# Cross-attention: the weighted sums issued two tiles at a time, and 128-column bf16 stationaries

## The chip, the cores and the metric

The kernel runs on one core of one Trainium2 chip, in one launch. The metric is the device time of an execution in microseconds; of the kernel before, three runs took 1100.05 us (median), 1098.34 and 1100.95 us.

## The reference

For 32 sequences of 56 rows of width 128, a cross-attention over 1500 context rows each is followed by a small mixture-of-experts layer. The change touches the cross-attention alone:

```python
q = relu(layernorm(x) @ Wq + bq); k = relu(ctx @ Wk + bk); v = relu(ctx @ Wv + bv)   # 16 heads of 8
attn = softmax(einsum('bhqd,bhkd->bhqk', q, k) / sqrt(8))
y = einsum('bhqk,bhkd->bhqd', attn, v)
x = x + relu(y.reshape(32, 56, 128) @ Wo + bo)
x = x + ffn(layernorm(x))        # rmsnorm, 4-head attention, 8 experts of which 2 count; not changed
```

## The kernel before

A sequence's 1500 context rows come as three chunks of 500, so 32 sequences make 96 chunks, and a chunk is one step. Six steps (two sequences) are written out as k = 0 to 5 and form one turn of the loop; a "batch" below is one sequence, three steps, so k and k + 3 do the same for neighbouring sequences. A chunk has four tiles of 125 context rows.

To keep fp32 precision with bf16 matmuls, keys and queries are each cut into three bf16 parts; six products of parts for two heads lie stacked on 96 partitions of `k_stack`, with three more rows (96 to 98) that subtract the row maximum. So each of the eight head pairs needs one matmul per tile.

Each engine has its own program, written out in order, and semaphores tie them. In a step, TensorE works on several chunks at once:

- `max_scores` (line 683): for the chunk four ahead, per head pair, one bf16 matmul of 112 query columns against 500 keys into one of two banks. VectorE reduces each bank to row maxima (line 443); a pair may start when the pair two before has been reduced.
- `keys` (715) for the chunk six ahead and `values` (725) for the chunk five ahead, in fp32. ScalarE (393, 397) and GpSimd (337 to 341) cut the keys into parts, DMAs stack them, and VectorE takes the values (526, 530).
- `scores` (666): for the present chunk, per tile, eight bf16 matmuls in two halves of four. A score matmul loads 125 key columns as the stationary operand and streams 112 query columns. A half goes into one of three banks, and waits until ScalarE has taken the exponentials (373) of the half three before.
- `pv` (699): the weighted sums of one tile, fp32, with 25 or 17 value columns as stationary, in column groups of 32 of the array. Six groups, each as two matmuls, so twelve per tile; four groups run beside each other, then two. The probabilities have three buffers, one per tile.
- once per batch: `max_rows` (744, in k = 2 and 5) writes the maxima as rows through eight small matmuls, also in a column group of 32, and ScalarE copies them into `q_turn` (405), for which the first scores of the next batch wait. `y_turn` (759, 762), VectorE's normalisation (464, 474) and `y_back` (771) belong to k = 0 and 3, `out_proj` (779) and VectorE's layer-norm statistics (486 to 516) to k = 1 and 4.

TensorE's order in a step, before: scores 0, max 0, pv 3 of the chunk before, max 1, scores 1, out_proj, max 2, pv 0, max 3, keys, max 4, values, max 5, scores 2, y_turn, max 6, pv 1, max_rows, scores 3, max 7, pv 2, y_back.

Of the kernel before, what the change touches and what calls it, by code (L numbers as in the profile page):

```python
# [27 lines left out]
PQ = 2 * SQ  # L28
CH = 500
TK = 125  # L30
NT = CH // TK
CPB = SK // CH
NCH = B * CPB
# [12 lines left out]
EPS_LN, EPS_RMS = 1e-5, 1e-6  # L46


GROUPS = [(0, 3, 0, 0, 0), (3, 3, 1, 0, 25), (6, 3, 2, 0, 50), (9, 3, 3, 0, 75),
          (12, 2, 0, 3 * SQ, 100), (14, 2, 1, 3 * SQ, 117)]  # L50
VW = 134
# [36 lines left out]
def cross_attention(nc, ins, t):  # L88
# [8 lines left out]
    with ExitStack() as ctx:  # L97
# [10 lines left out]
        k32 = sb("k32", [D, 2, CH])  # L108
        k_res = sb("k_res", [D, CH])
        kp = sb("kp", [D, 3, 3, CH], BF16)  # L110
        probs = sb("probs", [128, 3, H * SQ])
        q_max = sb("q_max", [ROWS, 2, HP * PQ], BF16)
        max_part = sb("max_part", [PQ, 2, HP, CPB])
        neg_max = sb("neg_max", [PQ, HP])
        max_res = sb("max_res", [PQ, HP])
# [40 lines left out]
        ident = sem("ident_ready")  # L156
        ones_ready = sem("ones_ready")
        ones_spread = sem("ones_spread")
        var_done = sem("var_done")
        std_done = sem("std_done")  # L160
        xn_done = sem("xn_done")
# [65 lines left out]
        def _(sp):  # L227
# [12 lines left out]
            def step(i, k):  # L240
                if isinstance(i, int) and i < 0 and k >= 2:
                    sp.wait_ge(q_zero, 3)
                    sp.wait_ge(q_ready, G)
                    sp.wait_ge(q_cut, G)
                    for j in range(3 * (k - 2), 3 * (k - 1)):
                        stack_q(j // 2, j % 2, slice(B_FIRST, B), q_rest_stacked)
                load_ctx(i, k + 6)
                n = at(i, k + 5)
                if isinstance(n, int) and 1 <= n < PERIOD:
                    sp.wait_ge(ones_ready, 1)  # L250
                    sp.dma_start(t.k_stack[SHIFT:DEEP, n, :, :], t.k_stack[SHIFT:DEEP, 0, :, :])\
                        .then_inc(ones_spread, 16)
                if there(n):
                    wait(sp, scores_done, 2 * NT * (n - 5))
                    sp.wait_ge(kcut_ready, n + 1)
                    for s in range(NSLOT):
                        sp.dma_start(t.k_stack[s:ROWS:NSLOT, (k + 5) % PERIOD, :, :],
                                     kp[:, (k + 5) % 3, K_PART[s], :]).then_inc(stack_loaded[(k + 5) % PERIOD], 16)


# [47 lines left out]
        def _(g):  # L308
# [8 lines left out]

            g.memset(t.k_stack[SHIFT:DEEP, 0, :, :].bitcast(U32), TWO_ONES).then_inc(ones_ready, 1)
            g.wait_ge(ones_ready, 1)
            for c in range(2):  # L320
                z = t.q_stack[:, 4 * c:4 * c + 4, :, B_FIRST:B, :].rearrange("p g h b q -> p (g h) (b q)")
                g.memset(z.bitcast(U32), 0).then_inc(q_zero, 1)
                g.wait_ge(q_zero, 2 + c)

            def step(i, k):
# [18 lines left out]
                if k % 3 == 0 and there(b, B):  # L344
                    if isinstance(b, int) and b in (0, 2):
                        g.wait_ge(q_stacked if b == 0 else q_rest_stacked, 16 * 2 * NSLOT)
                    g.tensor_copy(grid(q_max[:, kb % 2, :]), q_rows(b)).then_inc(qmax_ready, 1)
                b, kb = 2 * i + k // 3 + 1, k // 3 + 1
                if k % 3 == 1 and there(b, B):
                    g.tensor_copy(grid(t.q_turn[0:ROWS, kb % 2, :]), q_rows(b)).then_inc(qturn_ready, 1)  # L350
# [14 lines left out]
        def _(a):  # L365
            def exp(i, k, tile, half):
                n = at(i, k)
                if there(n):
                    j = 2 * NT * k + 2 * tile + half
                    a.wait_ge(scores_done, 2 * NT * n + 2 * tile + half + 1)  # L370
                    if half == 0:
                        wait(a, pv_done, NT * n + tile - 2)
                    a.activation(probs[0:TK, (NT * k + tile) % 3, HALF * half:HALF * (half + 1)],  # L373
                                 s_bank[j % 3][0:TK, 0:HALF], ACT.Exp, scale=SCALE).then_inc(probs_ready, 1)

            def turn_back(i, k):
# [61 lines left out]
        def _(v):  # L438
# [196 lines left out]
            v.tensor_tensor(t.const_row[:, :], ps[4][:, 0:D], bo_row[:, :], ALU.add).then_inc(row_ready, 1)  # L635
            for c in range(1, G):
                cut(c)

            step(-1, 0)
            steps(v, step)  # L640
# [8 lines left out]
        def _(pe):  # L649
            def scores(i, k, tile):  # L650

                n = at(i, k)
                if not there(n):
                    return
                if k % 3 == 0 and tile == 0:
                    b = 2 * i + k // 3
                    if isinstance(b, int) and b == 0:
                        pe.wait_ge(ones_spread, 16 * (PERIOD - 1))
                    pe.wait_ge(qturn_ready, b + 1)
                    pe.wait_ge(shift_ready, 2 * (b + 1))  # L660
                for half in range(2):
                    j = 2 * NT * k + 2 * tile + half
                    wait(pe, probs_ready, 2 * NT * n + 2 * tile + half - 2)
                    for p in range(4):
                        g = 4 * half + p
                        m = pe.matmul(s_bank[j % 3][0:TK, PQ * p:PQ * (p + 1)],  # L666
                                      t.k_stack[0:DEEP, k % PERIOD, g, TK * tile:TK * (tile + 1)],
                                      t.q_turn[0:DEEP, k // 3 % 2, PQ * g:PQ * (g + 1)], start=True, stop=True)
                    m.then_inc(scores_done, 1)

            def max_scores(i, k, pair):
# [3 lines left out]
                if pair == 0:  # L675
# [4 lines left out]
                    if kk % CPB == 0:  # L680
                        pe.wait_ge(qmax_ready, 2 * i + kk // CPB + 1)
                wait(pe, max_read, HP * n + pair - 1)
                pe.matmul(m_bank[pair % 2][0:PQ, 0:CH], q_max[:, kk // CPB % 2, PQ * pair:PQ * (pair + 1)],  # L683
                          t.k_stack[0:ROWS, kk % PERIOD, pair, :], start=True, stop=True).then_inc(maxs_done, 1)

            def pv(i, k, tile):

# [9 lines left out]
                for head, cnt, col_tile, col, vcol in GROUPS:  # L697
                    wd = DK * cnt + 1
                    m = pe.matmul(y_bank[32 * col_tile:32 * col_tile + wd, col:col + SQ * cnt],  # L699
                                  t.v_aug[:, k % PERIOD, tile, vcol:vcol + wd],  # L700
                                  probs[0:TK, (NT * k + tile) % 3, SQ * head:SQ * (head + cnt)],
                                  start=first and col == 0, stop=last, skip_group_check=True)
                m.then_inc(pv_done, 1)

# [77 lines left out]
            def step(i, k):  # L782

                scores(i, k, 0)
                max_scores(i, k, 0)
                pv(i if k else i - 1, k - 1 if k else PERIOD - 1, 3)
                max_scores(i, k, 1)
                scores(i, k, 1)
                out_proj(i, k)
                max_scores(i, k, 2)  # L790
                pv(i, k, 0)
                max_scores(i, k, 3)
                keys(i, k)
                max_scores(i, k, 4)
                values(i, k)
                max_scores(i, k, 5)
                scores(i, k, 2)
                y_turn(i, k)
                max_scores(i, k, 6)
                pv(i, k, 1)  # L800
                max_rows(i, k)
                scores(i, k, 3)
                max_scores(i, k, 7)
                pv(i, k, 2)
                y_back(i, k)

            pe.wait_ge(ident, 1)
# [21 lines left out]
            for c in range(1, G):  # L829
                queries(c)  # L830
            steps(pe, step)
            pv(NCH // PERIOD - 1, PERIOD - 1, 3)
            y_turn(NCH // PERIOD, 0)
            y_back(NCH // PERIOD, 0)
            out_proj(NCH // PERIOD, 1)
# [6 lines left out]
def program(nc, ins, out):  # L842
    with ExitStack() as ctx:
# [17 lines left out]
        with ExitStack() as attn:  # L861
# [7 lines left out]
            t.neg_bv = sa("neg_bv", [128, D])  # L869
            t.wo = sa("wo", [D, D])  # L870
            t.const_row = sa("const_row", [128, D])
            t.k_stack = sa("k_stack", [128, PERIOD, HP, CH], BF16)
            t.q_turn = sa("q_turn", [128, 2, HP * PQ], BF16)
            t.v_aug = sa("v_aug", [TK, PERIOD, NT, VW])
            t.q_stack = sa("q_stack", [ROWS, HP, 2, B, SQ], BF16)
# [624 lines left out]
```

## Time and profile before

| | |
|---|---|
| profiled execution | 1100.74 us, span 1099.0 us |
| TensorE matmuls (PE) | 1008.4 us, 92% |
| VectorE (DVE) | 862.7 us, 78% |
| ScalarE (ACT) | 590.6 us, 54% |
| GpSimd (POOL) | 408.2 us, 37% |
| granted TensorE clock, mean | 0.973 |
| chunk steps | from about 85 us to 929 us of the span |

Busy time counts a matmul from its start to its modelled end, so neighbouring matmuls overlap in the records: a group's length is the distance from its first start to its last end, and the start of the next group says what it really took. "DMA" and "issue" rows are not counted as busy.

### The profile page before, as it was taken

To read this page: it belongs to the slowest core of one execution; us is meant where nothing else is said; L and a number is where in the kernel's file an instruction comes from. 1 tells how busy PE (TensorE), PEld (TensorE's weight loads), DVE (VectorE), ACT (ScalarE), POOL (GpSimd) and SP (SyncE) were. 2 spreads that over 40 slices of the span, in tenths; PEclk is the share of its full clock that TensorE was granted. 3 is DMA by queue.
4 is the path that set the end of the run, shared out by engine and by line. 5 is a ranking of instruction groups with operands and counts; after the bars stand their busy time and mean duration, and the time that the engine had idled before them with its cause. 6 is when DMAs were issued, how large, how long until landed. Compare 5 with 4: busy or idle time off the path is not lost. (4 is left out here: it accounts for less than half of the span.)

```text
span 1099.0 us, 31857 instructions
## 1 busy us (share of the span) xinstructions
PE 1008.4 (92%) x11130; PEld 687.9 (63%) x11130; DVE 862.7 (78%) x2029; ACT 590.6 (54%) x1169; POOL 408.2 (37%) x377
## 2 busy tenths in 40 slices
PE   1569999999999999999999999999999998588998
PEld 0336666666666666666666666666666666375665
DVE  7657777888777787877777788778787771888998
ACT  1216666666666666666666666666666656353221
POOL 5334444444444444444444444444444420201000
PEclk9869999999999999999999999999999999799999
DMA  3464444444444444444444444444444420000001
GB/s 81 100 179 109 122 114 114 112 116 114 119 115 119 115 118 116 112 112 112 112 114 115 118 115 118 116 118 116 114 112 112 112 66 1 22 2 1 23 22 33
DMA packets 109371, 106.07 MB, mean 97 GB/s; under 512 B 14215, under 2 KB 108551, under 8 KB 109334
## 3 DMA queue, kind: packets, MB, share of 16 engines
q1 hardware_dynamic: 109334, 105.58, 36.6%
q8 instruction: 23, 0.38, 0.1%
q14 instruction: 14, 0.11, 0.0%
HBM read 28.01 MB, written 0.92 MB: 26 GB/s over the span
## 5 line engine op out<-in xcount | busy, mean ns | idle before, releaser
L443 DVE TENSOR_REDUCE max_part<-m_bank 112x1 f32<-112x500 f32 x768 | 506.5, 674 | 147.8 <-PE m_bank L683 138.7
L373 ACT ACTIVATE probs<-s_bank 125x448 f32<-125x448 f32 x768 | 375.4, 541 | 188.8 <-PE s_bank L666 186.5
L683 PE MATMUL m_bank<-k_stack,q_max 96*112 96x500 bf16 x768 | 304.0, 398 | 27.0 <-DVE max_part L443 22.5
L337 POOL TENSOR_TENSOR kp<-k,kp 128x500 bf16<-128x500 f32 x96 | 109.5, 1140 | 480.0 <-ACT kp L397 400.4
L699 PE MATMUL y_sum<-probs,v_aug 125*25 125x168 f32 (+1 forms) x4608 | 256.8, 298 | 0.2 <-ACT probs L373 0.2
L666 PEld LDWEIGHTS s_bank<-q_turn,k_stack 99*125 99x125 bf16 x3072 | 226.7, 139 | 44.6 <-issue 21.4
L666 PE MATMUL s_bank<-q_turn,k_stack 99*125 99x112 bf16 x3072 | 247.8, 224 | 1.1 <-ACT q_turn L405 0.6
L699 PEld LDWEIGHTS y_sum<-probs,v_aug 125*25 125x25 f32 (+1 forms) x4608 | 136.6, 101 | 105.6 <-issue 65.3
L683 PEld LDWEIGHTS m_bank<-k_stack,q_max 96*112 96x112 bf16 x768 | 99.9, 130 | 108.4 <-issue 51.1
L393 ACT ACTIVATE k<-bank_b,bk 128x500 f32<-128x500 f32 x96 | 65.0, 677 | 167.0 <-PE bank_b L715 167.0
L725 PEld LDWEIGHTS bank_a<-wv,cT 128*125 128x125 f32 x768 | 101.9, 192 | 28.1 <-issue 24.2
L341 POOL TENSOR_TENSOR kp<-k_res,kp 128x500 bf16<-128x500 f32 x96 | 109.4, 1140 | 7.5
L338 POOL TENSOR_TENSOR k_res<-k,kp 128x500 f32<-128x500 f32 x96 | 109.1, 1137 | 0.0
L715 PE MATMUL bank_b<-cT,wk 128*128 128x500 f32 x192 | 101.0, 608 | 5.1 <-DMA cT<-in_ctx 5.1
L725 PE MATMUL bank_a<-wv,cT 128*125 128x128 f32 x768 | 102.1, 277 | 0.0
L526 DVE TENSOR_TENSOR v_aug<-bank_a,neg_bv 125x384 f32<-125x384 f32 x96 | 53.4, 557 | 20.8 <-PE bank_a L725 20.5
L397 ACT ACTIVATE kp<-bank_b,bk 128x500 bf16<-128x500 f32 x96 | 64.3, 670 | 0.0
L1290 ACT ACTIVATE th<-ff_bank 128x448 f32<-128x448 f32 x36 | 19.3, 542 | 61.4 <-PE ff_bank L1407 61.4
L1415 PEld LDWEIGHTS ff_bank<-w,hid 128*128 128x128 f32 x288 | 37.9, 194 | 18.0 <-issue 17.6
L715 PEld LDWEIGHTS bank_b<-cT,wk 128*128 128x128 f32 x192 | 37.7, 198 | 9.1 <-DMA cT<-in_ctx 6.0
L1415 PE MATMUL ff_bank<-w,hid 128*128 128x128 f32 x288 | 38.6, 278 | 3.8 <-DVE x L1187 3.8
L1187 DVE SCALAR_TENSOR_TENSOR x<-ff_bank,comb_e,x 128x128 f32<-128x128 f32 x144 | 40.1, 341 | 0.4 <-PE ff_bank L1415 0.3
(172 smaller groups left out, 807.1 us busy)
## 6 DMA issues: line engine op xcount, KB each, us to landing
k_stack<-kp SPq DMA_DIRECT2D x576, 125.0 KB, 2.4
cT<-in_ctx SPq DMA_DIRECT2D x96, 250.0 KB, 2.8
q_stack<-qp SPq DMA_DIRECT2D x12, 210.0 KB
w<-in_W SPq DMA_DIRECT2D x27, 64.0 KB, 1.9
out<-x SPq DMA_DIRECT2D x8, 112.0 KB
x<-in_x SPq DMA_DIRECT2D x2, 336.0 KB
x<-in_x SPq DMA_DIRECT2D x2, 112.0 KB
q_stack<-qp SPq DMA_DIRECT2D x12, 14.0 KB
```

Source lines behind the costliest of these rows:

```text
L337: g.tensor_tensor(kp[:, k % 3, 1, :], k32[:, k % 2, :], kp[:, k % 3, 0, :], ALU.subtract)
L338: g.tensor_tensor(k_res[:, :], k32[:, k % 2, :], kp[:, k % 3, 0, :], ALU.subtract)\
L341: g.tensor_tensor(kp[:, k % 3, 2, :], k_res[:, :], kp[:, k % 3, 1, :], ALU.subtract)\
L373: a.activation(probs[0:TK, (NT * k + tile) % 3, HALF * half:HALF * (half + 1)], s_bank[j % 3][0:TK, 0:HALF], ACT.Exp, scale=SCALE).then_in ...
L393: a.activation(k32[:, k % 2, :], bank_b[:, 0:CH], ACT.Relu, bias=t.bk[:, 0:1])
L443: v.tensor_reduce(max_part[:, kk // CPB % 2, pair, kk % CPB:kk % CPB + 1], m_bank[pair % 2][0:PQ, 0:CH], AX_X, ALU.max).then_inc(max_read, 1)
L666: m = pe.matmul(s_bank[j % 3][0:TK, PQ * p:PQ * (p + 1)], t.k_stack[0:DEEP, k % PERIOD, g, TK * tile:TK * (tile + 1)], t.q_turn[0:DEEP, k ...
L683: pe.matmul(m_bank[pair % 2][0:PQ, 0:CH], q_max[:, kk // CPB % 2, PQ * pair:PQ * (pair + 1)], t.k_stack[0:ROWS, kk % PERIOD, pair, :], sta ...
L699: m = pe.matmul(y_bank[32 * col_tile:32 * col_tile + wd, col:col + SQ * cnt], t.v_aug[:, k % PERIOD, tile, vcol:vcol + wd], probs[0:TK, (N ...
L715: pe.matmul(bank_b[:, 0:CH], t.wk[:, :], cT[:, k % 3, :], start=True, stop=True).then_inc(keys_done, 1)
L725: m = pe.matmul(bank_a[0:TK, D * tile:D * (tile + 1)], cT[:, kk % 3, TK * tile:TK * (tile + 1)], t.wv[:, :], start=True, stop=True)
L1415: m = pe.matmul(down_bank[k % 2][:, D * n:D * n + D], hid[:, k % 3, 2 * n:2 * n + 2, :].rearrange("p n q -> p (n q)"), w2[:, k // G, :], s ...
```

## The change

Three things. The probabilities get six buffers (`NPR`), and ScalarE's wait on the weighted sums is moved accordingly. TensorE issues the weighted sums in twos: tiles 2 and 3 of the chunk before between max 0 and max 1, tiles 0 and 1 between max 3 and max 4, and `keys` moves ahead of max 3; after scores 2 and scores 3 no weighted sum stands any more. And the stationary operands of `scores` and `max_scores` take 128 columns in place of 125 and 112: each tile's slice reaches three columns into the next one's, the chunk is padded from 500 to 504 columns, and the extra result rows are read by nobody. The pads are zeroed once, by VectorE and GpSimd, and TensorE waits for `pad_zero` once.

```diff
+KC = 504
+FULL = 128
+NPR = 6
-        probs = sb("probs", [128, 3, H * SQ])
-        q_max = sb("q_max", [ROWS, 2, HP * PQ], BF16)
+        probs = sb("probs", [128, NPR, H * SQ])
+        q_max = sb("q_max", [ROWS, 2, HP * PQ + FULL - PQ], BF16)
...
+            g.memset(q_max[:, :, HP * PQ:HP * PQ + FULL - PQ], 0.0).then_inc(pool, 1)
+            g.wait_ge(pool, 2)
...
-                        wait(a, pv_done, NT * n + tile - 2)
+                        wait(a, pv_done, NT * n + tile - (NPR - 1))
...
+            v.wait_ge(q_cut, G)
+            v.memset(t.k_stack[0:ROWS, :, :, CH:KC], 0.0).then_inc(pad_zero, 1)
...
-                        m = pe.matmul(s_bank[j % 3][0:TK, PQ * p:PQ * (p + 1)],
-                                      t.k_stack[0:DEEP, k % PERIOD, g, TK * tile:TK * (tile + 1)],
+                        m = pe.matmul(s_bank[j % 3][0:FULL, PQ * p:PQ * (p + 1)],
+                                      t.k_stack[0:DEEP, k % PERIOD, g, TK * tile:TK * tile + FULL],
...
-                pe.matmul(m_bank[pair % 2][0:PQ, 0:CH], q_max[:, kk // CPB % 2, PQ * pair:PQ * (pair + 1)],
-                          t.k_stack[0:ROWS, kk % PERIOD, pair, :], start=True, stop=True).then_inc(maxs_done, 1)
+                pe.matmul(m_bank[pair % 2][0:FULL, 0:CH], q_max[:, kk // CPB % 2, PQ * pair:PQ * pair + FULL],
+                          t.k_stack[0:ROWS, kk % PERIOD, pair, 0:CH], start=True, stop=True).then_inc(maxs_done, 1)
...
                 scores(i, k, 0)
                 max_scores(i, k, 0)
-                pv(i if k else i - 1, k - 1 if k else PERIOD - 1, 3)
+                for tile in (2, 3):
+                    pv(i if k else i - 1, k - 1 if k else PERIOD - 1, tile)
                 max_scores(i, k, 1)
                 scores(i, k, 1)
                 out_proj(i, k)
                 max_scores(i, k, 2)
-                pv(i, k, 0)
+                keys(i, k)
                 max_scores(i, k, 3)
-                keys(i, k)
+                for tile in (0, 1):
+                    pv(i, k, tile)
                 max_scores(i, k, 4)
                 values(i, k)
                 max_scores(i, k, 5)
                 scores(i, k, 2)
                 y_turn(i, k)
                 max_scores(i, k, 6)
-                pv(i, k, 1)
                 max_rows(i, k)
                 scores(i, k, 3)
                 max_scores(i, k, 7)
-                pv(i, k, 2)
                 y_back(i, k)
...
-            t.k_stack = sa("k_stack", [128, PERIOD, HP, CH], BF16)
+            t.k_stack = sa("k_stack", [128, PERIOD, HP, KC], BF16)
```

The DMAs that stack the keys write into columns 0 to 500 of the padded rows. After the last step the program issues tiles 2 and 3 in place of tile 3 alone.

## Rows read from the trace of the kernel before

**Rows 1.** Windows: stretch, length, each engine's busy time, granted clock, DMA.

```profile
500.00:600.00 100.00, 98.34 (x1158) 67.55 (x1156) 80.01 (x180) 62.87 (x125) 44.34 (x42) 1.00 0.44 115
...
902.40:909.20 6.80, 6.80 (x70) 4.54 (x71) 2.42 (x8) 3.06 (x7) 0.00 (x0) 0.53 0.01 4
```

**Rows 2.** Order of time: start, length, operation; key projections six steps apart.

```profile
507.40 1.00 PE L715 MATMUL bank_b<-cT,wk 128*128 128x500 f32 x2
...
560.99 1.00 PE L715 MATMUL bank_b<-cT,wk 128*128 128x500 f32 x2
```

**Rows 3.** Groups by shape, 100 to 880 us: busy us, mean ns; matmuls.

```profile
L666 PE MATMUL s_bank<-q_turn,k_stack 99*125 99x112 bf16 x2800 | 224.0, 223 | 0.0
...
L699 PE MATMUL y_sum<-probs,v_aug 125*17 125x112 f32 x1402 | 126.8, 259 | 0.0
...
L744 PE MATMUL bank_a<-ident_b,max_cut 112*3 112x112 bf16 x116 | 10.5, 212 | 0.0
```

**Rows 4.** Order of time: TensorE around one weighted sum.

```profile
500.76 0.38 PE L683 MATMUL m_bank<-k_stack,q_max 96*112 96x500 bf16 x1
...
500.97 0.62 PE L666 MATMUL s_bank<-q_turn,k_stack 99*125 99x112 bf16 x8
...
501.43 0.38 PE L683 MATMUL m_bank<-k_stack,q_max 96*112 96x500 bf16 x1
...
501.74 0.66 PE L699 MATMUL y_sum<-probs,v_aug 125*25 125x168 f32 x12
...
502.33 0.67 PE L666 MATMUL s_bank<-q_turn,k_stack 99*125 99x112 bf16 x8
```

**Rows 5.** Order of time: TensorE, last step of a batch, rows of maxima.

```profile
510.00 0.38 PE L683 MATMUL m_bank<-k_stack,q_max 96*112 96x500 bf16 x1
...
510.83 0.36 PE L744 MATMUL bank_b<-ident_b,max_cut 112*3 112x112 bf16 x4
...
511.12 0.67 PE L666 MATMUL s_bank<-q_turn,k_stack 99*125 99x112 bf16 x8
```

**Rows 6.** Order of time: ScalarE in the same stretch.

```profile
509.97 0.98 ACT L373 ACTIVATE probs<-s_bank 125x448 f32<-125x448 f32 x2 [0.28 <-PE s_bank L666]
...
511.08 0.52 ACT L405 CAST q_turn<-bank_a 3x448 bf16<-3x448 f32 x1
...
511.51 0.52 ACT L405 CAST q_turn<-bank_b 3x448 bf16<-3x448 f32 x1
...
512.06 0.98 ACT L373 ACTIVATE probs<-s_bank 125x448 f32<-125x448 f32 x2
```

**Rows 7.** Order of time: VectorE normalises the sums, TensorE beside it.

```profile
519.06 0.42 PE L683 MATMUL m_bank<-k_stack,q_max 96*112 96x500 bf16 x1
519.28 0.25 DVE L464 RECIPROCAL y_rec<-bank_b 56x12 f32<-56x12 f32 x2
...
520.03 0.66 DVE L443 TENSOR_REDUCE max_part<-m_bank 112x1 f32<-112x500 f32 x1
```

**Rows 8.** Order of time: output projection, VectorE's first operation on it.

```profile
523.74 0.42 PE L779 MATMUL bank_b<-wo,ynT 128*56 128x128 f32 x2
...
524.20 0.29 DVE L486 TENSOR_TENSOR o_tmp<-bank_b,const_row 56x128 f32<-56x128 f32 x1
```

**Rows 9.** Order of time: VectorE's small copy, GpSimd beside it; a later wait.

```profile
501.05 0.15 DVE L516 COPY mv<-mv_new 56x2 f32 x1
...
501.19 1.14 POOL L337 TENSOR_TENSOR kp<-k,kp 128x500 bf16<-128x500 f32 x1 [5.18 <-ACT kp L397]
...
506.20 0.42 PE L683 MATMUL m_bank<-k_stack,q_max 96*112 96x500 bf16 x1 [0.18 <-DVE max_part L443]
```

**Rows 10.** Order of time: the same copy one batch on.

```profile
527.73 1.14 POOL L337 TENSOR_TENSOR kp<-k,kp 128x500 bf16<-128x500 f32 x1 [5.09 <-ACT kp L397]
...
528.03 0.87 DVE L516 COPY mv<-mv_new 56x2 f32 x1
...
530.31 0.42 PE L683 MATMUL m_bank<-k_stack,q_max 96*112 96x500 bf16 x1 [0.65 <-DVE max_part L443]
```

More of the change, by code:

```diff
@@ L158, in cross_attention @@
         ones_spread = sem("ones_spread")
+        pad_zero = sem("pad_zero")
         var_done = sem("var_done")
@@ L256, in step @@
                     for s in range(NSLOT):
-                        sp.dma_start(t.k_stack[s:ROWS:NSLOT, (k + 5) % PERIOD, :, :],
+                        sp.dma_start(t.k_stack[s:ROWS:NSLOT, (k + 5) % PERIOD, :, 0:CH],
                                      kp[:, (k + 5) % 3, K_PART[s], :]).then_inc(stack_loaded[(k + 5) % PERIOD], 16)
@@ L346, in step @@
                         g.wait_ge(q_stacked if b == 0 else q_rest_stacked, 16 * 2 * NSLOT)
-                    g.tensor_copy(grid(q_max[:, kb % 2, :]), q_rows(b)).then_inc(qmax_ready, 1)
+                    g.tensor_copy(grid(q_max[:, kb % 2, 0:HP * PQ]), q_rows(b)).then_inc(qmax_ready, 1)
                 b, kb = 2 * i + k // 3 + 1, k // 3 + 1
@@ L371, in exp @@
                     if half == 0:
-                        wait(a, pv_done, NT * n + tile - 2)
-                    a.activation(probs[0:TK, (NT * k + tile) % 3, HALF * half:HALF * (half + 1)],
+                        wait(a, pv_done, NT * n + tile - (NPR - 1))
+                    a.activation(probs[0:TK, (NT * k + tile) % NPR, HALF * half:HALF * (half + 1)],
                                  s_bank[j % 3][0:TK, 0:HALF], ACT.Exp, scale=SCALE).then_inc(probs_ready, 1)
@@ L658, in scores @@
                         pe.wait_ge(ones_spread, 16 * (PERIOD - 1))
+                        pe.wait_ge(pad_zero, 1)
                     pe.wait_ge(qturn_ready, b + 1)
@@ L700, in pv @@
                                   t.v_aug[:, k % PERIOD, tile, vcol:vcol + wd],
-                                  probs[0:TK, (NT * k + tile) % 3, SQ * head:SQ * (head + cnt)],
+                                  probs[0:TK, (NT * k + tile) % NPR, SQ * head:SQ * (head + cnt)],
                                   start=first and col == 0, stop=last, skip_group_check=True)
@@ L831, in _ @@
             steps(pe, step)
-            pv(NCH // PERIOD - 1, PERIOD - 1, 3)
+            for tile in (2, 3):
+                pv(NCH // PERIOD - 1, PERIOD - 1, tile)
             y_turn(NCH // PERIOD, 0)
```

## The prediction

> **What bounds the kernel now.** I read the windows first: between 500 and 600 us TensorE is busy 98.34 of 100 us, VectorE 80.01, ScalarE 62.87, at the full clock of 2.4 GHz [rows 1]. TensorE sets the pace of the steps. Then the order of time: the key projections of two steps six apart start at 507.40 and 560.99 us, so six steps take 53.59 us and one 8.93 [rows 2]; 96 of them are 857 of the 1099.0 us span. Busy time hides what TensorE loses, because a matmul's record runs on after its columns have streamed in. So the third view is the distance between starts, around one weighted sum [rows 4] and in the last step of a batch [rows 5]. Last come the few waits of TensorE [rows 9, 10] and what ScalarE and VectorE do beside the places that the change draws together [rows 6 to 8].
>
> **Pairing the weighted sums, what it takes away.** From a max matmul to the next ordinary matmul pass 0.21 us (500.76 to 500.97), to a weighted sum 0.31 (501.43 to 501.74) [rows 4]: entering costs 0.10. The sum's twelve matmuls span 0.66, the last alone 0.26 [rows 3], so the last starts at 0.40; its 112 fp32 columns stream for about 0.10 (twice the 0.049 of 112 bf16 columns, below). That makes 0.50 of work, but the next group starts after 0.59: 0.09 for leaving. That group then lasts 0.67 in place of 0.62 [rows 4], since its first load has no matmul to hide behind: 0.05. One excursion into the column groups costs 0.24 us over its work. A batch has twelve, and six go. The Trainium skill says the same of the cause ("TensorEngine Tiling (Array Packing)", section "Key Properties": changing the tiling mode drains the engine), which is why I expect nothing lost between the two tiles of a pair, both in one mode.
>
> The sixth is not saved. In k = 2 the rows of maxima are in a column group too and slip under the end of pv 1: 510.00 to 511.12, plus 0.05 for the load, is 1.17 us from max 6 to scores 3 [rows 5]. Alone they need 0.21 + 0.10 + 8 x 0.049 + 0.14 = 0.84, and pv 1 another 0.50 elsewhere: 0.17 more than now. Per batch 5 x 0.24 - 0.17 = 1.03 us saved.
>
> **The 128 columns.** Score matmuls follow each other at (0.62 - 0.223) / 7 = 0.057 us [rows 3, 4]. The rows of maxima stream the same 112 bf16 columns but load only 3, and follow at (0.36 - 0.212) / 3 = 0.049 us [rows 3, 5]. So the load, not the stream, sets the score pitch. A 128-column bf16 load is not in the trace. One end: time in proportion to columns, 0.057 x 128 / 125 = 0.0585. Other end: the load stops being the limit, 0.049. A load quicker by a sixth already reaches the lower end, and a full-width stationary is the only thing the edit buys with its padding; I take 0.049, with 0.7 to 0.3 as my own judgement, since no row decides. Per batch 96 score matmuls x 0.008 = 0.77, and the bare loads after some eight mode changes halve from 0.05: 0.20. Together 0.97; at the other end a loss of 96 x 0.0014 = 0.13.
>
> The Trainium skill ("TensorE: Matmul & The Clock Gate", section "Weight-path perf modes — Fast Weight Load (FWL) and DoubleRow") has a rule that bears on this choice: a stationary of 128 columns in a type other than fp32 is loaded by a faster path, about twice as fast as measured there. By it the sum is that of the lower end; no run here shows it yet.
>
> So TensorE sheds 2.0 us a batch, 64 us over 32 batches, if nothing else became late. **Most of it turns into waits**, because scores 2, max 6, scores 3, max 7 and scores 0 now stand together without 0.5 to 0.7 us of weighted sums between them.
>
> - *Scores 0 of the next batch* wait for `q_turn` and a free bank. ScalarE from the start of scores 2 (0.46 before 510.00): first exponential at 0.43 (509.97), 0.40 with quicker scores; the second 0.44 later (two take 0.98, one 0.54); first copy 0.44 after that, the second 0.43 later, next exponential 0.55 later, ending after 0.54 [rows 6]: 2.80, with 0.05 for the signal 2.85. TensorE arrives after 0.39 + 0.21 + 0.10 + 0.39 + 0.12 + 0.39 + 0.21 + 0.20 = 2.01 (scores, max, entry, rows, exit, scores, max, half of scores 0). Wait 0.84 per batch; none today, as scores 0 start 0.46 + 0.21 + 0.74 = 1.41 after scores 3.
> - *y_back* waits for VectorE's normalisation. It begins at 519.28 and ends with the next reduce at 520.03, plus 0.08 to the last result and 0.05 [rows 7]: 520.16. After max 6 at 519.06 now come only max, scores, max: 0.21 + 0.04 + 0.39 + 0.21, so 519.91. Wait 0.25.
> - *keys* in k = 1 and 4 share a bank with the output projection. From the projection's start to VectorE's sum over it 524.20 + 0.29 - 523.74 = 0.75, with the signal 0.80 [rows 8]; TensorE's way there shrinks to the projection (0.35 of its row's 0.42, an estimate) and one max (0.21). Wait 0.24.
> - Scores 3 in k = 1 and 4 and max 1 come 0.2 and 0.1 early for the exponentials and the reduce: 0.3.
> - *Max 7 in k = 1*. VectorE's small copy takes 0.15 us when it starts ahead of GpSimd's subtraction (501.05 against 501.19), 0.87 when it starts 0.30 behind it (528.03, 527.73), ending as that does [rows 9, 10]: it waits until GpSimd's instruction is over. TensorE then stands 0.65 us beyond the modelled end, 0.8 in stream time; with the 0.18 of another step (0.35) that is 1.15 per two batches, 0.6 per batch. In the new order a pair of sums (1.24) lies between keys and this copy, so it comes about 0.9 (k = 4) and, with today's 0.30 + 0.14 between the two batches, up to 1.3 (k = 1; I take 1.1, as TensorE's waits come to both) after GpSimd's start. GpSimd's instruction ends at 1.14, the next follows at once. The first waits 0.2; the second meets the seam and waits nothing or another 1.1. With the wait, max 7 stands 1.3 in one batch and 0.2 in the other: 0.75. The 0.18 of the other step goes, as its cover grows.
>
> New waits 0.84 + 0.25 + 0.24 + 0.3 + 0.75 = 2.38, old ones 0.6: net 1.78. Net gain 2.0 - 1.78 = 0.22 us a batch, 7 us over 32.
>
> **The rest.** The memsets run once, ahead of the steps: nothing where a load is awaited, at most some 0.5 us (three times the 0.15 of the small copy [rows 9]); I take 0.3. Six buffers of probabilities cover the later sums, so ScalarE's wait on them never binds: costs nothing. The 112 to 128 columns of the max loads stand behind a stream of 0.2 us. Key DMAs keep 1000-byte rows. The last four steps have no max matmuls, and pv 1 there stands right behind scores 1, about 0.4 us before its exponentials: less the excursions saved there: 0 to +1 us, I take 0.7.
>
> Sum: 1100.74 (the profiled execution, 0.7 above the median of the runs) - 7 + 1 = 1094.7; 1094 on the median's scale.
>
> **Rivals.**
> 1. *The copy meets the seam and slips through*: 1.1 us less wait per two batches, 16 x 1.1 = 18: 1075. For it: some hundredths of a us decide whether the copy starts ahead of the next subtraction. Against: today one batch of two meets one [rows 9, 10].
> 2. *Slower: the wider loads are not quicker.* Then 0.97 becomes -0.13, 1.10 a batch or 35 us lost; slower scores give back half of it as shorter waits (the 0.84 falls to 0.6, the 0.25 to 0.1, the others by 0.1 to 0.2). Loss 0.5 a batch, 16 us: 1110. It decides from a score pitch of about 0.053 us. For it: no row shows a quick load. Against: the lower end needs a sixth only.
> 3. *Pairs drain between their tiles*, the change doing nothing there: 5 x 0.24 comes back, less the waits that it covers, +20: 1115. Against it: the rows of maxima follow the sums without a gap today [rows 5].
> 4. *The clock falls*: after a stretch in which TensorE waited on reduces, 902.4 to 909.2 us ran at 0.53, close to 1.2 GHz [rows 1]. One such fall per batch would cost some 3 us each, 1190. Against: waits as long as 0.8 us do not trip it today.
> 5. *The waits are smaller than worked out*, each having been taken as late as it can be: half of them gone gives 1.2 a batch, 38 us: 1060.
>
> **How the numbers follow.** Chances: forecast 0.40 (its own range 1084 to 1100), rivals 1 to 5: 0.20, 0.22, 0.06, 0.03, 0.09. The range 1066 to 1112 leaves out most of rivals 3 to 5. A change under 0.2%, 2.2 us, cannot be told from none here. Faster: most of the forecast's 0.40 (0.33), rival 1, rival 5: 0.62. Within: 0.04 of the forecast and the edges of 2: 0.10. Slower: 0.28.
>
> **What would show it.** Right: L699 in groups of 24 about 1.16 us long, twice a step; L666 groups of eight at 0.56 us; TensorE waits on ScalarE at each third step's first scores, on `yn` before L771, on VectorE before L683 in k = 1; TensorE's share falling below 95%. Wrong: an L666 load as long as today, L699 groups of twelve with a gap, a mean granted clock under 0.95, or no new waits at all.

## The result, and the profile after

The changed kernel takes 1088.73 us (median of four runs, 1087.18 to 1089.31) against 1099.87 of the kernel before: ratio 0.9898, 95% interval 0.988 to 0.9915. The forecast was 1094, faster.

The changed program has other line numbers: scores 675, max 692, weighted sums 708, keys 724, values 734, rows of maxima 753, `y_back` 780, output projection 788; VectorE's small copy 522; GpSimd's first subtraction 343.

The windows, as in [rows 1] (stretch, length, busy time of TensorE, its loads, VectorE, ScalarE, GpSimd, granted clock, DMA):

```profile
500.00:600.00 100.00, 95.66 (x1172) 62.43 (x1163) 77.38 (x186) 61.12 (x125) 43.27 (x41) 1.00 0.45 119
```

TensorE's share falls from 98.34 to 95.66 at the same clock: it works less, and it waits where it did not. The mean granted clock is 0.970 after 0.973. Six steps, to be held against [rows 2]:

```profile
457.69 1.00 PE L724 MATMUL bank_b<-cT,wk 128*128 128x500 f32 x2
...
510.43 1.00 PE L724 MATMUL bank_b<-cT,wk 128*128 128x500 f32 x2
```

They take 52.74 us in place of 53.59, 0.42 us less for each batch of three steps. Over 32 batches that is 13.6 us; the span shrinks by 11.8 (1099.0 to 1087.2), so nearly 2 us are lost outside the steps. The loss is at the start: the first `y_turn` begins at 119.0 us after 116.8, with a granted clock of 0.73 after 0.80 between 50 and 100 us. Experiment 3, whose edit moves one VectorE instruction, has 119.5, so runs differ by as much there.

The groups by shape that answer to [rows 3] (busy us, mean ns of one, then idle time before), 100 to 870 us:

```profile
L675 PE MATMUL s_bank<-q_turn,k_stack 99*128 99x112 bf16 x2808 | 208.2, 213 | 15.7 <-ACT q_turn L411 9.0 <-issue 0.3 <-ACT probs L379 0.2
L675 PEld LDWEIGHTS s_bank<-q_turn,k_stack 99*128 99x128 bf16 x2809 | 169.5, 98 | 67.7 <-issue 18.5 <-ACT probs L379 15.8
```

The loads of the kernel before, 100 to 880 us:

```profile
L666 PEld LDWEIGHTS s_bank<-q_turn,k_stack 99*125 99x125 bf16 x2800 | 206.0, 138 | 37.9 <-issue 19.1 <-ACT probs L373 2.6
```

The load of 128 columns takes 98 ns; the load of 125 columns took 138. The matmuls of a score group now follow at (0.56 - 0.213) / 7 = 0.050 us, after 0.057. The order of time for TensorE, over the last step of a batch and the places where the new order bites, beside [rows 4, 5, 7, 8]:

```profile
492.89 0.39 PE L692 MATMUL m_bank<-k_stack,q_max 96*128 96x500 bf16 x1
493.42 1.08 PE L724 MATMUL bank_b<-cT,wk 128*128 128x500 f32 x2
494.34 0.38 PE L692 MATMUL m_bank<-k_stack,q_max 96*128 96x500 bf16 x1
...
497.64 0.84 PE L675 MATMUL s_bank<-q_turn,k_stack 99*128 99x112 bf16 x8
498.51 0.39 PE L692 MATMUL m_bank<-k_stack,q_max 96*128 96x500 bf16 x1
498.73 0.62 PE L675 MATMUL s_bank<-q_turn,k_stack 99*128 99x112 bf16 x8
499.21 0.38 PE L692 MATMUL m_bank<-k_stack,q_max 96*128 96x500 bf16 x1
499.52 1.14 PE L708 MATMUL y_sum<-probs,v_aug 125*25 125x168 f32 x24
500.59 0.38 PE L692 MATMUL m_bank<-k_stack,q_max 96*128 96x500 bf16 x1
500.81 0.56 PE L675 MATMUL s_bank<-q_turn,k_stack 99*128 99x112 bf16 x8
501.21 0.38 PE L692 MATMUL m_bank<-k_stack,q_max 96*128 96x500 bf16 x1
...
505.35 0.38 PE L692 MATMUL m_bank<-k_stack,q_max 96*128 96x500 bf16 x1
505.94 0.36 PE L753 MATMUL bank_a<-ident_b,max_cut 112*3 112x112 bf16 x4 [0.21 <-DVE v_aug L536]
506.13 0.36 PE L753 MATMUL bank_b<-ident_b,max_cut 112*3 112x112 bf16 x4
506.42 0.57 PE L675 MATMUL s_bank<-q_turn,k_stack 99*128 99x112 bf16 x8
506.83 0.38 PE L692 MATMUL m_bank<-k_stack,q_max 96*128 96x500 bf16 x1
507.53 0.85 PE L675 MATMUL s_bank<-q_turn,k_stack 99*128 99x112 bf16 x8 [0.33 <-ACT q_turn L411]
508.22 0.38 PE L692 MATMUL m_bank<-k_stack,q_max 96*128 96x500 bf16 x1
...
515.63 0.38 PE L692 MATMUL m_bank<-k_stack,q_max 96*128 96x500 bf16 x1
516.18 0.33 PE L780 MATMUL bank_b<-ident,yn 128*128 128x128 f32 x1 [0.17 <-DVE yn L480]
```

Where nothing holds TensorE, a max follows scores after 0.39 to 0.40 us (500.81 to 501.21) and scores follow a max after 0.22 (500.59 to 500.81). A pair of sums takes 1.07 (499.52 to 500.59), keys 0.84 (501.42 to 502.26). Every distance beyond these is taken as a wait. The trace names who ended the first part of some: ScalarE's `q_turn` before scores 0, VectorE's `yn` before `y_back` and its values before the rows of maxima, and for keys, in 22 of 29 batches, VectorE's sum over the projection. The others it books on the weight loads ahead of the matmuls: 15.8 us on ScalarE's exponentials and 21.8 on VectorE's reduces, from 100 to 870 us.

| wait per batch, us | forecast | measured | from |
|---|---|---|---|
| scores 0 of a batch, before and within the group | 0.84 | 0.78 | 506.83 to 507.53, and to 508.22 |
| `y_back` | 0.25 | 0.33 | 515.63 to 516.18 |
| keys, before and within the group | 0.24 | 0.39 | 492.89 to 493.42, less 0.21, and to 494.34, less 0.84 |
| scores 3 and the next scores 0, k = 1 and 4 | 0.3 | 0.37 | 0.84 - 0.56, and 498.73 to 499.21, less 0.39 |
| max 7 in k = 1 and 4 | 0.75 | 0.20 | 497.64 to 498.51, less 0.39 and the 0.28 within the group |
| rows of maxima, for VectorE's values | none | 0.28 | 505.35 to 505.94, less 0.31 |
| sum | 2.38 | 2.35 | |

### The profile page after: what moved, and what is told of

The parts are those of the page before. It is cut to its first block and busy times, and to the rows that moved or that the text cites. A ratio compares the mean times of both kernels' runs of the same rounds, so it can differ in the third digit from the quotient of the medians.

```text
span 1087.2 us, 31871 instructions
## 1 busy us (share of the span) xinstructions
PE 969.0 (89%) x11130; PEld 639.6 (59%) x11130; DVE 836.0 (77%) x2030; ACT 580.8 (53%) x1169; POOL 407.8 (38%) x378
## 5 line engine op out<-in xcount | busy, mean ns | idle before, releaser
L449 DVE TENSOR_REDUCE max_part<-m_bank 112x1 f32<-112x500 f32 x768 | 495.0, 672 | 151.2 <-PE m_bank L692 147.2
L379 ACT ACTIVATE probs<-s_bank 125x448 f32<-125x448 f32 x768 | 365.3, 546 | 270.9 <-PE s_bank L675 266.3
L692 PE MATMUL m_bank<-k_stack,q_max 96*128 96x500 bf16 x768 | 293.1, 385 | 16.5 <-DVE max_part L449 9.3
L675 PE MATMUL s_bank<-q_turn,k_stack 99*128 99x112 bf16 x3072 | 227.7, 213 | 19.1 <-ACT q_turn L411 10.5
L675 PEld LDWEIGHTS s_bank<-q_turn,k_stack 99*128 99x128 bf16 x3072 | 184.5, 98 | 76.6 <-issue 21.7
L708 PE MATMUL y_sum<-probs,v_aug 125*25 125x168 f32 (+1 forms) x4608 | 220.1, 295 | 1.0 <-ACT probs L379 0.9
L708 PEld LDWEIGHTS y_sum<-probs,v_aug 125*25 125x25 f32 (+1 forms) x4608 | 145.8, 101 | 105.2 <-ACT probs L379 42.7
L692 PEld LDWEIGHTS m_bank<-k_stack,q_max 96*128 96x128 bf16 x768 | 74.6, 97 | 97.6 <-issue 50.4
L724 PEld LDWEIGHTS bank_b<-cT,wk 128*128 128x128 f32 x192 | 34.3, 194 | 23.4 <-issue 13.3
```

Of the source, the lines that this page charges most:

```text
L379: a.activation(probs[0:TK, (NT * k + tile) % NPR, HALF * half:HALF * (half + 1)], s_bank[j % 3][0:TK, 0:HALF], ACT.Exp, scale=SCALE).then_ ...
L449: v.tensor_reduce(max_part[:, kk // CPB % 2, pair, kk % CPB:kk % CPB + 1], m_bank[pair % 2][0:PQ, 0:CH], AX_X, ALU.max).then_inc(max_read, 1)
L675: m = pe.matmul(s_bank[j % 3][0:FULL, PQ * p:PQ * (p + 1)], t.k_stack[0:DEEP, k % PERIOD, g, TK * tile:TK * tile + FULL], t.q_turn[0:DEEP, ...
L692: pe.matmul(m_bank[pair % 2][0:FULL, 0:CH], q_max[:, kk // CPB % 2, PQ * pair:PQ * pair + FULL], t.k_stack[0:ROWS, kk % PERIOD, pair, 0:CH ...
L724: pe.matmul(bank_b[:, 0:CH], t.wk[:, :], cT[:, k % 3, :], start=True, stop=True).then_inc(keys_done, 1)
```

## The experiments

Each was timed in five rounds beside the kernel before (medians 1100.7 to 1102.5 us); ratios are to it, with 95% intervals. The changed kernel's 1088.73 stands beside 1099.87, so a distance from it holds to some 2 us; the time of six steps, from the traces, is the finer measure.

**1. The 128 columns alone.** The order and the three buffers stay as before; only the `FULL` and `KC` lines of the change, with the memsets of the pads and `pad_zero`, are kept.

```diff
-                for tile in (2, 3):
-                    pv(i if k else i - 1, k - 1 if k else PERIOD - 1, tile)
+                pv(i if k else i - 1, k - 1 if k else PERIOD - 1, 3)
...
```

> The 128-column stationaries alone: TensorE's order and the three buffers of probabilities are those of the kernel before. Theory (the wider loads are worth some 30 us by themselves, and the new order gives most of it back as waits): score pitch 0.049 in place of 0.057 us, 3072 x 0.008 = 25 us, and shorter bare loads after each mode change, some 8 per batch x 0.03 x 32 = 8 us; of these 33 us some 5 come back as longer waits of the max matmuls on VectorE, since their cover shrinks: 1100 - 28 = 1072, well below the 1089 of the changed kernel. Rival (the pairs bring the gain, the widths little): 1090 to 1096.

1072.28 us, 0.9729 (0.9705 to 0.9754): the widths bring about 29 us, and this part alone beats the whole change by 16. Its steps take 51.75 us for six, 0.92 us less a batch than before; the step of the forecast said 0.97. But the 0.92 is net of longer waits of the max matmuls (total, times, longest, 100 to 870 us, the kernel before and this one):

```profile
PE m_bank L683 <- DVE max_part L443: 11.8, 29, 0.7
```

```profile
PE m_bank L692 <- DVE max_part L449: 18.8, 30, 0.7
```

That is some 0.24 us a batch more (0.31 by the distances between starts), so the widths shed about 1.2. The forecast left out the loads of the max matmuls. In the kernel before, one that follows a weighted sum leads on to keys after 0.25 us (507.15 to the 507.40 of [rows 2]), here (as in the changed kernel, 500.59 to 500.81) after 0.22:

```profile
507.15 0.42 PE L683 MATMUL m_bank<-k_stack,q_max 96*112 96x500 bf16 x1
```

Eight max matmuls of a batch follow a weighted sum or other fp32 work in this way: 0.3 us.

**2. The pairs and the six buffers alone.** Stationaries of 125 and 112 columns.

```diff
-NPR = 3
+NPR = 6
...
+                for tile in (2, 3):
+                    pv(i if k else i - 1, k - 1 if k else PERIOD - 1, tile)
...
```

> The new order and the six buffers alone, stationaries of 125 and 112 columns as before. Theory (drains saved per batch 1.0 us, eaten by new waits on ScalarE and VectorE of some 1.3 less the old 0.6): 1100 - 10 = 1090 if VectorE's small copy stays short as in the changed kernel, 1107 if it meets GpSimd again. Rival (the pairs bring the gain): 1089 or less, with hardly more wait than before, so within 2 us of the changed kernel, and the widths alone bring nothing.

1106.13 us, 1.0032 (1.0016 to 1.0049): the new order by itself loses. VectorE's small copy was short in it (0.22 to 0.25 us), so the case without that wait had named 1090, and it missed by 16. By the distances between starts, summed as in the table above, TensorE waits 2.0 us a batch here, after 0.66 in the kernel before. Among its waits, 100 to 870 us (total, times, longest), none of which the kernel before has:

```profile
PE s_bank L667 <- ACT q_turn L406: 7.0, 28, 0.3
PE bank_a L745 <- DVE v_aug L531: 2.0, 13, 0.2
```

**3. and 4. The small copy ahead of reduce 4,** in the kernel before and in the changed one: the same move meets GpSimd's subtraction at another moment.

```diff
-                pair_max(i, k, 4)
                 statistics_c(i, k)
+                pair_max(i, k, 4)
```

> The kernel before with one line moved: VectorE's small copy (statistics_c) ahead of the fifth reduce in place of behind it, so some 0.7 us earlier, ahead of GpSimd's subtraction in both batches. Theory (in the kernel before the copy is held by GpSimd's instruction for 0.7 us in one batch of two, and TensorE waits 0.65 us for it): the copy falls to 0.15 us in both, that wait goes, 16 x 0.65 = 10 us: 1090. Rival (the reduce would be late anyway, the wait stands for something else): 1099 to 1101.

1098.76 us, 0.9968 (0.9949 to 0.9986): 3 us, not 10; the theory missed. The copy takes 0.16 us in every batch and max 7 no longer waits, but of its 0.8 us in two batches ([rows 10]: 0.65 beyond the modelled end) only 0.29 came back (53.59 to 53.30 us for six steps): TensorE now waits longer before the max matmuls around it.

> The changed kernel with the same line moved. There GpSimd begins about 0.15 us before the copy would now start, so the copy should be held for 0.6 to 1.1 us in every batch and the fifth to eighth reduce come late behind it. Theory: TensorE waits longer before max 6 or 7, some 0.1 to 0.5 us a batch, 1089 + 3 to 16 = 1092 to 1105. Rival (the length of the copy is covered): 1088 to 1090, although the copy is 0.6 us or longer.

1097.86 us, 0.9962 (0.9946 to 0.9979), 7 to 9 us above the changed kernel (by the ratios and by the medians). The copy is held in one batch of two, not in every one as the theory had it. VectorE and GpSimd in order of time, k = 1:

```profile
473.62 1.13 POOL L343 TENSOR_TENSOR kp<-k,kp 128x500 bf16<-128x500 f32 x1 [5.03 <-ACT kp L403]
473.82 0.95 DVE L522 COPY mv<-mv_new 56x2 f32 x1 [0.16 <-DVE mv_new L513]
474.71 1.13 POOL L344 TENSOR_TENSOR k_res<-k,kp 128x500 f32<-128x500 f32 x1
```

The copy starts 0.20 us behind the subtraction and ends with it, at 474.77 and 474.75. In the changed kernel it comes late enough:

```profile
469.54 1.14 POOL L343 TENSOR_TENSOR kp<-k,kp 128x500 bf16<-128x500 f32 x1 [5.02 <-ACT kp L403]
...
470.45 0.25 DVE L522 COPY mv<-mv_new 56x2 f32 x1
...
470.64 1.15 POOL L344 TENSOR_TENSOR k_res<-k,kp 128x500 f32<-128x500 f32 x1
```

It meets only the last 0.23 us of the first subtraction and ends at 470.70, and the second does not hold it: the way of rival 1. In experiment 4 the copy takes 0.7 us longer in one batch of two, and six steps take 0.62 more (53.36 after 52.74): nearly all of the hold arrives. A hold by a whole second subtraction, for which rival 1 has its 18 us, is in no run.

**5. The widths, and no meeting with GpSimd.** Experiment 1, with GpSimd's copy of the next batch's queries made a step later (5a), and the small copy early as well (5b).

```diff
+            def turned_queries(i, k):
+                b, kb = 2 * i + k // 3 + 1, k // 3 + 1
+                if k % 3 == 2 and there(b, B):
+                    g.tensor_copy(grid(t.q_turn[0:ROWS, kb % 2, :]), q_rows(b)).then_inc(qturn_ready, 1)
...
                     g.tensor_tensor(kp[:, k % 3, 1, :], k32[:, k % 2, :], kp[:, k % 3, 0, :], ALU.subtract)
+                turned_queries(i, k)
...
-                if k % 3 == 1 and there(b, B):
-                    g.tensor_copy(grid(t.q_turn[0:ROWS, kb % 2, :]), q_rows(b)).then_inc(qturn_ready, 1)
```

> The 128 columns alone, and only GpSimd's copy of the next batch's queries is made one step later; the small copy of the statistics stays where it was. Theory: the cut of the maxima takes 0.17 us in every batch in place of 0.17 and 0.79, and the wait of TensorE behind it goes: 0.3 us a batch at most, 1062 to 1066. Rival: that cut is off the path, 1070 to 1073.

> The 128 columns alone (order and buffers as before), and two moves on other engines: the statistics' small copy stands ahead of VectorE's reduce 4, and GpSimd's copy of the next batch's queries into q_turn is made one step later, so that neither VectorE's small copy nor its cut of the maxima meets a GpSimd instruction. Theory: in the widths-only kernel (1072) these meetings (0.81 in place of 0.15 us, 0.79 in place of 0.17) hold VectorE's reduces, and through them TensorE's max matmuls, about 0.6 us each once in two batches: gone, the steps k = 1 and k = 3 come down to their partners' 8.5 and below, 1054 to 1062. Rival: TensorE's waits there only stand in for time that it would lose one step later, as moving the copy alone did in the kernel before (3 us): 1067 to 1072.

1061.99 us, 0.9638 (0.9611 to 0.9666), and 1054.49, 0.9573 (0.9546 to 0.9601). Both theories held. In experiment 1 the small copy and the last cut of the maxima still meet GpSimd in one batch of two; VectorE in order of time:

```profile
463.83 0.81 DVE L522 COPY mv<-mv_new 56x2 f32 x1
...
493.09 0.79 DVE L573 TENSOR_TENSOR max_cut<-max_res,max_cut 112x8 bf16<-112x8 f32 x1
```

In 5b they take 0.16 to 0.17 us in every batch (the first cut of the maxima still meets GpSimd in one batch of two, and takes 0.47 us there). The two moves together are worth 18 us, without any pair.

**6. The second pair moved back between scores 2 and scores 3.** The changed kernel otherwise.

```diff
-                for tile in (0, 1):
-                    pv(i, k, tile)
-                max_scores(i, k, 4)
                 values(i, k)
-                max_scores(i, k, 5)
+                max_scores(i, k, 4)
                 scores(i, k, 2)
                 y_turn(i, k)
-                max_scores(i, k, 6)
+                max_scores(i, k, 5)
+                for tile in (0, 1):
+                    pv(i, k, tile)
                 max_rows(i, k)
+                max_scores(i, k, 6)
                 scores(i, k, 3)
```

> The changed kernel (pairs of weighted sums, six buffers, 128 columns), but the second pair stands between scores 2 and scores 3: after max 3 come values, max 4, scores 2, y_turn, max 5, tiles 0 and 1, max_rows, max 6, scores 3. Theory: pairing itself is sound, and what eats its gain is the place: with nothing but maxima between scores 2, scores 3 and the next scores 0, TensorE waits for ScalarE's exponentials and copies (0.33 us or more before scores 0 of a batch, a group of 0.85 in place of 0.56). With 1.1 us of sums back in between, these waits go, and the rows of maxima slip under the sums again (0.17 us a batch): below the widths alone (1072), 1060 to 1068. Rival: the pair itself is what is late (its exponentials, its values, or the following load), wherever it stands: 1085 to 1090 as in the changed kernel.

1056.83 us, 0.9596 (0.9568 to 0.9624): 32 us below the changed kernel, somewhat beyond the theory's end. The last step of a batch, TensorE:

```profile
486.63 0.38 PE L692 MATMUL m_bank<-k_stack,q_max 96*128 96x500 bf16 x1
486.94 1.14 PE L708 MATMUL y_sum<-probs,v_aug 125*25 125x168 f32 x24
487.93 0.36 PE L753 MATMUL bank_a<-ident_b,max_cut 112*3 112x112 bf16 x4
...
489.03 0.38 PE L692 MATMUL m_bank<-k_stack,q_max 96*128 96x500 bf16 x1
489.42 0.85 PE L675 MATMUL s_bank<-q_turn,k_stack 99*128 99x112 bf16 x8
490.11 0.38 PE L692 MATMUL m_bank<-k_stack,q_max 96*128 96x500 bf16 x1
```

The rows of maxima start under the end of the pair again, and the trace records no wait before them. Before scores 0 TensorE waits 0.17 us (489.03 to 489.42, less 0.22) in place of 0.48, and it waits no more for `yn`; the 0.30 within that group stay. GpSimd is not the reason: it holds VectorE's small copy longer here (0.29 to 0.59 us in 29 of 30 batches) than in the changed kernel. So the second pair's place was what cost; experiment 10 tests the pairs themselves.

**7. Less work for ScalarE at the seam.** The changed kernel; VectorE copies one of the two halves of the rows. In the run this copy stands behind reduce 5, not 4 as the expectation says.

```diff
-                    for half, bank in enumerate((bank_a, bank_b)):
+                    for half, bank in ((1, bank_b),):
...
+                    v.wait_ge(mrow_done, 2 * b + 1)
+                    v.tensor_copy(t.q_turn[SHIFT:SHIFT + 3, (k + 1) // 3 % 2, 0:HALF],
+                                  bank_a[SHIFT:SHIFT + 3, 0:HALF]).then_inc(shift_a, 1)
```

> The changed kernel, except that VectorE in place of ScalarE copies the first of the two halves of the rows of maxima into q_turn (right behind its reduce 4). Theory: the wait before scores 0 of a new batch is for ScalarE, which has two exponentials and two copies (about 1.9 us) between the rows and these scores; with one copy less on it the wait of 0.33 us and part of the one inside the group go, 0.25 to 0.4 us a batch: 1076 to 1082. Rival: that wait only hides another that is late anyway (the exponentials of scores 3, the normalisation): 1087 to 1091.

1079.47 us, 0.9794 (0.9766 to 0.9822), as the theory said. The seam, TensorE:

```profile
477.79 0.38 PE L702 MATMUL m_bank<-k_stack,q_max 96*128 96x500 bf16 x1
478.25 0.76 PE L685 MATMUL s_bank<-q_turn,k_stack 99*128 99x112 bf16 x8
478.84 0.38 PE L702 MATMUL m_bank<-k_stack,q_max 96*128 96x500 bf16 x1
```

From max 7 to the max behind scores 0 pass 1.05 us in place of 1.39.

**8. Experiment 6, and the small copy where GpSimd rests** (behind reduce 1 of k = 2 and 5). Later expectations call this kernel g1.

```diff
-                if k % 3 == 1 and there(b, B):
-                    r, pair = (slice(64, 64 + SQ), i - 1) if k == 1 else (slice(0, SQ), i)
+                if k % 3 == 2 and there(b, B):
+                    r, pair = (slice(64, 64 + SQ), i - 1) if k == 2 else (slice(0, SQ), i)
...
                 pair_max(i, k, 1)
+                statistics_c(i, k)
```

> The kernel with the second pair between scores 2 and scores 3 (1056.8), and VectorE's small copy of the statistics moved from k = 1 and 4 to k = 2 and 5, behind its reduce 1, where GpSimd has no instruction under way. Theory: the copy held for 0.59 us makes the reduces 5 to 7 late, and TensorE's last max of these steps starts 0.48 (k = 1) and 0.29 us (k = 4) late; gone, that is up to 12 us over 16 pairs of batches: 1044 to 1050. Rival: the step then waits as long for something else (the exponentials, the keys' bank): 1054 to 1057.

1059.51 us, 0.961 (0.9582 to 0.9639): the theory missed, nothing was gained. The copy takes 0.15 to 0.17 us now, and the reduces behind it come earlier. But then, VectorE in order of time (the second fence is experiment 6 at the same place):

```profile
459.48 0.18 DVE L567 TENSOR_REDUCE max_cut<-max_part 112x8 bf16<-112x24 f32 x1
...
459.77 0.53 DVE L570 TENSOR_TENSOR max_cut<-neg_max,max_cut 112x8 bf16<-112x8 f32 x1
```

```profile
457.13 0.18 DVE L567 TENSOR_REDUCE max_cut<-max_part 112x8 bf16<-112x24 f32 x1
...
457.43 0.24 DVE L570 TENSOR_TENSOR max_cut<-neg_max,max_cut 112x8 bf16<-112x8 f32 x1
```

And GpSimd's copy of the queries in experiment 8:

```profile
459.35 0.93 POOL L356 COPY q_turn<-q_stack 96x896 bf16 x1
```

The cut, being earlier, meets that copy sooner and is held to its end (460.30 and 460.28). Counted from the step's keys (453.44 and 450.79), the cut starts 0.31 us earlier in experiment 8 and ends 0.02 earlier (6.86 against 6.88).

**9. Experiment 8 with the edit of 7** (behind reduce 5), later called g2.

> The kernel of g1, and VectorE in place of ScalarE copies the first half of the rows of maxima (behind its reduce 5). Theory: what is left of the seam between two batches is ScalarE's line of exponentials and copies: some 0.16 us before scores 3 and 0.17 inside scores 0 of a new batch, 0.3 us a batch, 10 us: 1035 to 1042. Rival: VectorE, with one more instruction, becomes as late as ScalarE was: no gain, 1044 to 1050, or worse.

1051.41 us, 0.9544 (0.9518 to 0.957): 8 us below experiment 8, near the 10 forecast, though the time itself lies above the named stretch because experiment 8 does.

**10. Experiment 8 with its pairs parted** by a max matmul.

```diff
                 scores(i, k, 0)
-                max_scores(i, k, 0)
-                for tile in (2, 3):
-                    pv(i if k else i - 1, k - 1 if k else PERIOD - 1, tile)
+                pv(i if k else i - 1, k - 1 if k else PERIOD - 1, 2)
+                max_scores(i, k, 0)
+                pv(i if k else i - 1, k - 1 if k else PERIOD - 1, 3)
...
```

> The kernel of g1 with its pairs parted: one max matmul stands between the two weighted sums of each pair, everything else the same. Theory: each of the two parted pairs of a step pays one entry into and one exit from the column groups more, 0.22 us each (max to sum 0.306 in place of 0.215, two sums alone 2 x 0.597 against a pair's 1.074, 0.01 behind): up to 6 x 0.22 = 1.3 us a batch, 42 us, less what the waits of other engines give back; 20 to 42 us above g1. Rival: pairing itself saves nothing that reaches the end, since other engines set the pace there: within 8 us of g1.

1081.09 us, 0.9812 (0.9785 to 0.9839): 21.6 us above experiment 8. TensorE around one parted pair:

```profile
480.37 0.67 PE L708 MATMUL y_sum<-probs,v_aug 125*25 125x168 f32 x12
480.97 0.39 PE L692 MATMUL m_bank<-k_stack,q_max 96*128 96x500 bf16 x1
481.29 0.67 PE L708 MATMUL y_sum<-probs,v_aug 125*25 125x168 f32 x12
481.88 0.39 PE L692 MATMUL m_bank<-k_stack,q_max 96*128 96x500 bf16 x1
```

From the first sum to the max behind the second pass 1.51 us; a pair with a plain max takes 1.07 + 0.22. The difference, 0.22 us, is what a pair saves. Six per batch would be 1.3 us, 42 over all; six steps grow by 1.60 (50.73 to 52.33), 0.80 a batch. By the distances between starts, four of the six cost 0.22, the one behind `y_turn` 0.12 and the one ahead of the rows of maxima 0.04, together 1.04; the other 0.24 are waits that the parted order has no more. So the pairs do save time that reaches the end.

**11. Experiment 9, and GpSimd's copy of the queries a step later** (the edit of 5a).

> The kernel of g2 (pairs apart, statistics' copy late, first half of the rows by VectorE), and GpSimd's copy of the next batch's queries made one step later, behind the first subtraction of k = 2 and 5. Theory: moving the small copy alone gained nothing because the 0.31 us that VectorE won in k = 1 were lost again at its cut of the maxima in k = 2, whose second instruction then met GpSimd's copy of the queries and took 0.53 in place of 0.24 us, ending as that copy ended; with the copy of the queries away the 0.3 us reach TensorE, up to 10 us over 32 batches: 1039 to 1045. Rival: what paces these steps is something else (the exponentials before the pair, the output projection's bank), and the meeting only filled time that would be waited anyway: 1048 to 1053.

1043.53 us, 0.9481 (0.9443 to 0.9519), as the theory said: with the meeting gone, 8 us come that experiment 8 did not bring. Whether the late small copy is needed for them is not shown; no run moves the queries alone in this order. The cut in question, 100 to 830 us, duration min/median/max in ns:

```profile
L583 DVE TENSOR_TENSOR max_cut<-neg_max,max_cut x30: 173/174/179, 102.2 to 825.0; 112x8 bf16<-112x8 f32 x30
```

In experiment 8 the same view has:

```profile
L570 DVE TENSOR_TENSOR max_cut<-neg_max,max_cut x29: 527/653/812, 104.7 to 814.9; 112x8 bf16<-112x8 f32 x29
```

This version is the fastest of the study, 45 us below the changed kernel. Experiment 5b, without any pair, lies 11 us above it; the edit of 7 was not tried there, so how much of the 11 the pairs bring stays open.

## Why the prediction was right

**The balance.** The forecast was a small difference of two large terms, and both had nearly their size. Saved per batch: 2.0 forecast; a gain of 0.42 and new waits of 2.35, less the 0.6 of old waits taken from [rows 9, 10], leave 2.2. Gain: 0.22 forecast, 0.42 measured. The 0.2 us between them are 6 us over 32 batches; the time came out 5.3 below 1094, the nearly 2 us outside the steps standing against the 1 that was allowed for them. That the sum of the waits fits (2.35 for 2.38) is luck: one was 0.55 too long, and the others together 0.52 too short.

**The widths** were right in kind and somewhat small: pitch 0.049 forecast, 0.050 measured, 0.97 us a batch against 0.92 net and about 1.2 before longer waits (experiment 1). "The 112 to 128 columns of the max loads stand behind a stream of 0.2 us" priced these loads at nothing; they brought 0.3. Rival 2 is refuted by the pitch. By the rule of the Trainium skill that was cited ("TensorE: Matmul & The Clock Gate", section "Weight-path perf modes — Fast Weight Load (FWL) and DoubleRow") this was to be expected, and the trace agrees in kind: the load's record falls from 138 to 98 ns, a factor of 1.4 where the page has about 2; the pitch falls less still, to that of the rows of maxima [rows 5], whose loads are of three columns.

**The pairs' own saving** was right: 0.24 us forecast, 0.22 measured with the quicker loads (experiment 10), and within a pair nothing drains, against rival 3: the second tile adds 0.48 us (1.07 less the 0.59 of one alone), its work by the forecast's 0.50. "TensorEngine Tiling (Array Packing)", section "Key Properties" of the Trainium skill gives the cause, a drain at a change of mode; the trace agrees, with 0.10 us for going in (480.97 to 481.29 against 0.22) and 0.12 for coming out (two sums alone 1.19, a pair 1.07).

**What the new order costs** was near: it was to take 1.78 net of the waits that went, and to save 1.03, so to lose 0.75 us a batch by itself. On top of the widths it lost 0.50 (51.75 to 52.74 us for six steps), with the old widths 0.14 (53.59 to 53.87). The difference between the two fits the reason given under rival 2, that quicker scores bring TensorE to the waits sooner: summed alike by the distances between starts, the waits are 2.0 us a batch with the old widths and 2.4 with the new.

**Two steps failed, and offset each other in part.** "With the wait, max 7 stands 1.3 in one batch and 0.2 in the other: 0.75" was mis-sized: the copy passed as in rival 1, and max 7 waits 0.20. So the condition of rival 1 came true and its 1075 did not: with this step alone put right, the forecast's own sum comes to about 1076, and it is the waits missed or taken too short that bring the time back to 1088.7. What a hold costs depends on what follows it: of 0.8 us experiment 3 got 0.29 back, of 0.7 us experiment 4 lost 0.62. And a wait was missing. Drawing the weighted sums out of k = 2 also brings the rows of maxima closer to the values, whose bank they share, and VectorE takes the values too late for that: 0.28 us a batch. The step "alone they need 0.84" counted their matmuls and not the bank; from max 6 to scores 3 it is 1.07 (505.35 to 506.42). Keys (0.15), `y_back` (0.08) and scores 3 with the next scores 0 (0.07) also waited longer than worked out.

**Rivals 4 and 5.** No fall of the clock: 1.00 from 500 to 600 us, and in every other 100 us from 100 to 800. Of the signs named, TensorE's share fell only to 95.66%, not below 95; the pairs (1.14 us), the score groups (0.56) and the waits on ScalarE and `yn` came as named. The waits were not half of those worked out. They are avoidable, though: experiment 6 removes 1.06 us a batch (52.74 to 50.62 us for six steps) with one move.

## What to carry to other kernels

A chain of other engines' work needs cover on the engine that sets the pace. When matmuls are drawn together, list for each place they leave what was finished in their shadow (here exponentials, copies, a normalisation, a shared bank): the saving of 0.22 us a pair was real and was outweighed by the waits on those four. Time each half of a change of two halves alone: here one half held the whole gain and more. And before pricing a held instruction at its full length, ask what its engine or its waiter meets next: an instruction freed of one meeting may run into another, as in experiment 8, where the gain came only once the second meeting was gone too.

## What the runs showed of the hardware

Two kinds of small VectorE instruction, 0.15 to 0.17 us by themselves, last until the GpSimd instruction under way is over: the copy of 56 x 2 values takes 0.25, 0.59, 0.81 or 0.95 us then, the cut of 112 x 8 values 0.53, 0.65 or 0.79. Not every one does: the reduction at 459.48 in experiment 8, also beside GpSimd's copy of the queries, takes its 0.18 us as elsewhere. Of two GpSimd instructions in a row only the one under way held the copy: that of 470.45 ended at the seam, and the next ran on beside VectorE's work. The Trainium skill says so of the cause ("SBUF — State Buffer", section "SBUF: two separate sides": VectorE and GpSimd share a pair of ports; a GpSimd instruction, or one of VectorE in a two-port mode or with two inputs from SBUF, holds it for its whole length if it starts first, and the other is blocked); the trace agrees, with the ends 0.02 us apart in experiments 4 and 8.
